# Projection tiles in strips, first rows between stores, last batch in quarters, last parts stored after the first scores

### What does this kernel compute?

```python
def layernorm(x): ...                      # over the last axis, eps 1e-5

def attn(x):
    xd = (x @ W_down).reshape(b, t, 16, 16)
    keys = einsum('bthk,hik->bthi', xd, tokeys) * 16 ** -0.25
    queries = einsum('bthk,hik->bthi', xd, toqueries) * 16 ** -0.25
    values = einsum('bthk,hik->bthi', xd, tovalues)
    a = softmax(einsum('bqhs,bkhs->bhqk', queries, keys))
    return einsum('bhqk,bkhs->bqhs', a, values).reshape(b, t, e) @ W_unify + b_unify

def ffn(x):
    xm = mix_kernel[0] * x[t-1] + mix_kernel[1] * x[t] + mix_kernel[2] * x[t+1]
    h = einsum('bsd,pdm->bspm', xm, W1) + b1
    paths = einsum('bspm,pmd->bspd', h, W2) + b2
    idx = argmax(tanh(xm @ Wo1 + bo1) @ Wo2 + bo2)
    return layernorm(x + paths[idx]) * gamma + beta

x = x + layernorm(attn(layernorm(x)))
x = x + layernorm(ffn(layernorm(x)))
```

### Which lines change?

The row loads of the first pair's first group are issued in four portions between the stores of batches 1 and 2. The last batch's stores are issued after the first scores are computed, behind the row loads of the second group; a branch taken only for large scores stores them earlier. VectorE waits for them before it first writes `comb`. Each early tile's product is computed as four strips of 32 output partitions. The last batch is finished in quarters of 256 rows, the last two partly together; work is divided anew between VectorE, GpSimd and the scalar engine, and its result is stored in four pieces.

```diff
-        def row_loads(eng, n, g, done, shift):
+        def row_loads(eng, n, g, done, shift, pairs=range(len(PART_PAIRS))):
...
-            for r, (qp, kp) in enumerate(PART_PAIRS):
+            for r in pairs:
+                qp, kp = PART_PAIRS[r]
                 eng.dma_start(qrows[g][r * S:(r + 1) * S, :, :], heads(0, qp)).then_inc(done, 16)
...
                               shift_d[bass.ds(n, 1), g].rearrange("n j r t -> (n r) j t")).then_inc(done, 16)
+        def by_quarter(q):
+            return HALVES * (B - 1) + q + 1
+        def quarter(q):
+            return slice(q * QT, (q + 1) * QT)
...
-            def store_parts(b):
+            def store_parts(b, c, done):
+                sp.wait_ge(l_ready, CHUNKS * b + c + 1)
+                for w in range(2):
+                    for r in range(PARTS):
+                        sp.dma_start(
+                            qk_d[w, r, bass.ds(U * b, U), :, c * CHUNK:(c + 1) * CHUNK].rearrange("u d t -> d u t"),
+                            parts[c][:, w * PARTS + r, :, :]).then_inc(done, 16)
+            fetched = {(1, 0): range(0, 1), (1, 1): range(1, 2), (2, 0): range(2, 4), (2, 1): range(4, 6)}
+            for b in range(B - 1):
                 for c in range(CHUNKS):
-                    sp.wait_ge(l_ready, CHUNKS * b + c + 1)
-                    for w in range(2):
-                        for r in range(PARTS):
-                            sp.dma_start(
-                                qk_d[w, r, bass.ds(U * b, U), :, c * CHUNK:(c + 1) * CHUNK].rearrange("u d t -> d u t"),
-                                parts[c][:, w * PARTS + r, :, :]).then_inc(parts_stored[c], 16)
-            store_parts(0)
-            store_parts(1)
-            for c in range(CHUNKS):
-                sp.wait_ge(parts_stored[c], 16 * 2 * PARTS)
-            row_loads(sp, 0, 0, rows_loaded[0], False)
-            with sp.Fori(2, B) as b:
-                store_parts(b)
-            row_loads(sp, 0, 1, rows_loaded[1], False)
-            for c in range(CHUNKS):
-                sp.wait_ge(parts_stored[c], 16 * 2 * PARTS * B)
+                    store_parts(b, c, parts_stored[c])
+                    if (b, c) == (1, 0):
+                        for k in range(CHUNKS):
+                            sp.wait_ge(parts_stored[k], 16 * 2 * PARTS)
+                    if (b, c) in fetched:
+                        row_loads(sp, 0, 0, rows_loaded[0], False, fetched[b, c])
             sp.wait_ge(shift_zeroed, 16)
...
             def row_maxima():
+                for c in range(CHUNKS):
+                    store_parts(B - 1, c, kept)
+                sp.wait_ge(kept, 16 * CHUNKS * 2 * PARTS)
+                for c in range(CHUNKS):
+                    sp.wait_ge(parts_stored[c], 16 * 2 * PARTS * (B - 1))
                 sp.wait_ge(rows_loaded[0], 16 * (ROW_DMAS - 1))
...
+            sp.wait_ge(scores_done, 1)
+            row_loads(sp, 0, 1, rows_loaded[1], False)
+            for c in range(CHUNKS):
+                store_parts(B - 1, c, parts_stored[c])
+            for c in range(CHUNKS):
+                sp.wait_ge(parts_stored[c], 16 * 2 * PARTS * B)
             def across(v, n):
...
-            with sp.Fori(0, B) as b:
+            with sp.Fori(0, B - 1) as b:
                 for h in range(HALVES):
...
                                  res[:, h * HT:(h + 1) * HT, :]).then_inc(stored[h], 16)
+            for q in range(QUARTERS):
+                if q == 0:
+                    sp.wait_ge(res_ready, by_quarter(q))
+                else:
+                    sp.wait_ge(last_quarter, q)
+                sp.dma_start(out_d[B - 1, :, quarter(q), :], res[:, quarter(q), :]).then_inc(stored[q // 2], 16)
             for h in range(HALVES):
-                sp.wait_ge(stored[h], 16 * (B + 1))
+                sp.wait_ge(stored[h], 16 * (B + 2))
...
                     residual(b - 1, 1)
-                half_root(ln_t, b, 0)
                 if not last:
+                    half_root(ln_t, b, 0)
                     layer_shift(b, 0)
...
                     inverse_root(ln_r, b + 2, every)
-                if last:
-                    half_root(ln_v, b, 0)
-                    residual(b, 0)
+            def quarter_shift(q):
+                inverse_root(ln_t, HALVES * (B - 1) + q, quarter(q))
+                pool.wait_ge(ln_t.rstd_ready, by_quarter(q))
+                pool.tensor_tensor(shift_t[:, quarter(q)], ln_t.mean[:, quarter(q)], ln_t.rstd[:, quarter(q)],
+                                   ALU.mult).then_inc(shift_t_ready, 1)
+            def quarter_beta(q):
+                pool.wait_ge(gamma_done, by_quarter(q))
+                part_ = tsb[:, quarter(q), :]
+                pool.tensor_tensor(part_, part_, bet[:, :, :].broadcast_to([P, QT, E]), ALU.add).then_inc(beta_done, 1)
+            def quarter_residual(q):
+                pool.wait_ge(w_ready, by_quarter(q))
+                part_ = res[:, quarter(q), :]
+                at = TILES * (B - 1) + q * QT
+                pool.tensor_tensor(part_, part_, xall[:, at:at + QT, :], ALU.add).then_inc(res_ready, 1)
...
                 sequence(b, b == 0, b == B - 1, b < B - 2)
-            half_root(ln_t, B - 1, 1)
-            half_root(ln_v, B - 1, 1)
-            residual(B - 1, 1)
+            quarter_shift(0)
+            quarter_shift(1)
+            quarter_beta(0)
+            quarter_shift(2)
+            quarter_beta(1)
+            inverse_root(ln_v, HALVES * (B - 1), quarter(0))
+            inverse_root(ln_t, HALVES * (B - 1) + 3, quarter(3))
+            inverse_root(ln_v, HALVES * (B - 1) + 1, quarter(1))
+            quarter_residual(0)
+            inverse_root(ln_v, HALVES * (B - 1) + 2, slice(2 * QT, 4 * QT))
...
                 sequence(b, b == 0, b == B - 1, b < B - 2)
-            last_norm(B - 1, 1)
+            def quarter_norm(q):
+                act.wait_ge(shift_t_ready, by_quarter(q))
+                for t in range(q * QT, (q + 1) * QT):
+                    ins = act.activation(tsb[:, t, :], tsb[:, t, :], ACT.Identity, bias=shift_t[:, t:t + 1],
+                                         scale=ln_t.rstd[:, t:t + 1])
+                ins.then_inc(normed, 1)
+            def quarter_result(q):
+                act.wait_ge(stored[q // 2], 16 * B)
+                act.wait_ge(shift_v_ready, by_quarter(q))
+                for t in range(q * QT, (q + 1) * QT):
+                    ins = act.activation(res[:, t, :], tsb[:, t, :], ACT.Identity, bias=shift_v[:, t:t + 1],
+                                         scale=ln_v.rstd[:, t:t + 1])
+                ins.then_inc(w_ready, 1)
+            for q in range(3):
+                quarter_norm(q)
+            for q in range(3):
+                quarter_result(q)
...
         def _(dve):
-            def statistics(ln, call, n, source, dynamic=False, sign=1.0):
+            def statistics(ln, call, n, source, dynamic=False, sign=1.0, taken=None):
...
                     dve.wait_ge(ln.var_ready, call)
+                if taken is None:
+                    taken = call
                 dve.wait_ge(ln.step, LEVELS * call + 2)
...
                 if later:
-                    dve.wait_ge(ln.rstd_ready, call)
+                    dve.wait_ge(ln.rstd_ready, taken)
                 dve.wait_ge(ln.step, LEVELS * call + 3)
...
             def turn_back(n):
+                if n == 0:
+                    for c in range(CHUNKS):
+                        dve.wait_ge(parts_stored[c], 16 * 2 * PARTS * B)
                 dve.wait_ge(scaled_done, GROUPS * (n + 1))
                 dve.transpose(comb[:, bass.ds(n, 1), :].rearrange("p n t -> p (n t)"), num[:, :]).then_inc(comb_ready, 1)
-            for c in range(CHUNKS):
-                dve.wait_ge(parts_stored[c], 16 * 2 * PARTS * B)
...
                 statistics(ln_t, HALVES * b + h, slice(h * HT, (h + 1) * HT), lambda t: tsb[:, t, :],
-                           sign=1.0 if b == B - 1 else -1.0)
-            def scaled(b, h):
-                dve.wait_ge(ln_t.rstd_ready, HALVES * b + h + 1)
-                for t in range(h * HT, (h + 1) * HT):
-                    ins = dve.scalar_tensor_tensor(tsb[:, t, :], tsb[:, t, :], ln_t.mean[:, t:t + 1], gam[:, 0, :],
-                                                   ALU.subtract, ALU.mult)
-                link(ins)
-            def shifted(b, h):
-                for t in range(h * HT, (h + 1) * HT):
-                    ins = dve.scalar_tensor_tensor(tsb[:, t, :], tsb[:, t, :], ln_t.rstd[:, t:t + 1], bet[:, 0, :],
-                                                   ALU.mult, ALU.add)
-                link(ins)
+                           sign=-1.0)
...
             def scaled_stats(b, h):
-                if b < B - 1:
-                    dve.wait_ge(beta_done, HALVES * b + h + 1)
+                dve.wait_ge(beta_done, HALVES * b + h + 1)
                 statistics(ln_v, HALVES * b + h, slice(h * HT, (h + 1) * HT), lambda t: tsb[:, t, :])
...
```

(89 more changed lines are left out.)

### Where does the old version spend its time?

One profiled execution on the slowest core, in us unless ns is written; L12 is line 12 of the kernel. 1 busy time (PEld: TensorE's weight loads), 2 busy tenths in 40 slices (PEclk: granted clock), 3 DMA queues, 4 the chain that ended last, 5 costly groups with the idle time before them and its releaser, 6 DMA issues.

```text
span 828.6 us, 17754 instructions
## 1 busy us (share of the span) xinstructions
PE 741.6 (90%) x7200; PEld 343.8 (41%) x7200; DVE 308.3 (37%) x710; ACT 627.7 (76%) x803; POOL 137.9 (17%) x146
## 2 busy tenths in 40 slices
PE   3887489999999999999999999999999987999870
PEld 2444233333333333333333333333374845656360
DVE  6798611011011011103041011034164679575774
ACT  3777389999999999999999998989835463553411
POOL 6344230000000000001000000000100334441333
PEclk9999789999999999999999999999999998999995
DMA  4549484276357256236336336240000000001011
GB/s 147 179 153 215 165 148 65 22 99 77 64 53 91 37 56 79 39 42 78 43 39 78 42 39 78 35 46 2 2 0 1 1 1 26 26 1 51 2 51 51
DMA packets 43953, 50.20 MB, mean 61 GB/s; under 512 B 9333, under 2 KB 31294, under 8 KB 43878
## 3 DMA queue, kind: packets, MB, share of 16 engines
q1 hardware_dynamic: 42470, 48.55, 34.3%
q10 hardware_dynamic: 1408, 0.57, 0.3%
HBM read 31.93 MB, written 17.17 MB: 59 GB/s over the span
## 4 chain that ended last, share of the span: by engine, by line
PE 69%; DVE 14%; issue 6%; ACT 5%; DMA 2%; POOL 1%; SPq 1%; DVEq 0%; POOLq 0%; ACTq 0%
PE psum L1376 26%; PE psum L1357 25%; PE psum L1510 5%; PE psum L1483 3%; ACT region L677 3%; DVE region L1063 2%; PE psum L1456 2%; PE psum L1391 2%; DMA qk_parts<-comb 2%; PE psum L1281 2%; DVE comb L858 1%; DVE ln_v_stats L808 1%; DVE amax L863 1%; DVE vall L1098 1%; PE psum L1433 1%
## 5 line engine op out<-in xcount | busy, mean ns | idle before, releaser
L677 ACT ACTIVATE region<-psum 128x1024 f32<-128x1024 f32 x512 | 471.6, 1119 | 25.7 <-PE psum L1357 25.7
L1357 PE MATMUL psum<-region 99*32 99x512 bf16 x4096 | 273.4, 381 | 9.2 <-issue 8.9
L1376 PE MATMUL psum<-region 128*32 128x512 f32 x2048 | 271.9, 598 | 2.2 <-ACT region L677 1.0
L1357 PEld LDWEIGHTS psum<-region 99*32 99x32 bf16 x4096 | 118.4, 96 | 215.4 <-issue 151.9
L972 DVE STREAM_TRANSPOSE region<-psum 128x512 f32<-128x512 f32 x32 | 22.9, 717 | 400.5 <-PE psum L1376 400.4
L1376 PEld LDWEIGHTS psum<-region 128*32 128x32 f32 x2048 | 55.5, 109 | 86.5 <-ACT region L677 55.6
L515 POOL COPY region<-vall 128x512 f32<-128x512 f32 x16 | 11.8, 741 | 394.4 <-PE psum L1376 394.4
L1510 PE MATMUL psum<-w,vall 128*128 128x256 f32 x320 | 70.9, 380 | 0.0
L1483 PE MATMUL psum<-region,w 128*128 128x512 f32 x128 | 61.5, 603 | 5.3 <-DVE vall L1098 5.3
L1510 PEld LDWEIGHTS psum<-w,vall 128*128 128x128 f32 x320 | 60.6, 190 | 10.6 <-issue 2.4
L758 ACT ACTIVATE region<-region,shift_v,ln_v_rstd 128x256 f32<-128x256 f32 x32 | 16.6, 590 | 56.1 <-DVE shift_v L1147 56.1
(11 more groups left out here) (150 smaller groups left out, 627.3 us busy)
## 6 DMA issues: line engine op xcount, KB each, us to landing
region<-qk_parts SPq DMA_DIRECT2D x192, 128.0 KB
qk_parts<-comb SPq DMA_DIRECT2D x48, 256.0 KB, 3.2
xall<-in_L_attn_x SPq DMA_DIRECT2D x8, 512.0 KB, 4.0
out<-region SPq DMA_DIRECT2D x8, 512.0 KB, 3.0
w<-in_L_ffn_W SPq DMA_DIRECT2D x1, 512.0 KB
w<-in_L_ffn_W SPq DMA_DIRECT2D x2, 256.0 KB
shift_parts<-zeros SPq DMA_DIRECT2D x1, 384.0 KB, 2.4
region<-shift_parts SPq DMA_DIRECT2D x14, 24.0 KB
```

What stands on the lines that cost most here:

```text
L677: act.activation(probs[:, s % PROBS, :], bank(2 * SLOT[s], 2), ACT.Exp, scale=SCALE).then_inc(exp_done, 1)
L1357: ins = pe.matmul(bank(2 * SLOT[s] + c)[strip:strip + 32, :], krows[g][0:ROWS, j, kt * P + strip:kt * P + strip + 32], qrows[g][0:ROWS, j, ...
L1376: ins = pe.matmul(bank(6 + c)[j * 32:(j + 1) * 32, :], vst[g][:, kt, j, :], probs[:, (m * JH + j) % PROBS, c * CHUNK:(c + 1) * CHUNK], sta ...
```

### How long did it take before?

| | us |
|---|---|
| median of 3 runs (lowest, highest) | 826.81 (824.47, 828.55) |
| the profiled execution's own time | 830.5 |
| its span in the profile | 828.6 |
| PE busy | 741.6 (90%) |
| ACT busy | 627.7 (76%) |
| DVE busy | 308.3 (37%) |
| POOL busy | 137.9 (17%) |

### What did the forecast say?

Prediction: projection stalls on stores behind row loads, TensorE and the scalar engine are both full in attention, and VectorE sets the tail's end. 826.8 - 7 - 4 - 4 = 812 us, range 806 to 819 us.

### Did it help?

Faster: a run takes 2.4% less time than it did.

The changed kernel takes 806.91 us (median of 4 runs, 805.26 to 808.91) against 826.66 us of the kernel before (median of 4 runs, 824.47 to 828.55). The ratio is 0.9763, with a 95% interval of 0.973 to 0.9796: 19.8 us less. The profiled execution took 808.91 us, with a span of 807.1 us.

What follows compares the result with a forecast made beforehand.

Steps and rivals of the forecast that it cites:

- The order of the DMAs: Projection: row loads spread between stores remove most of a 4.64 us scalar-engine wait and 3.0 us of slower products; 7 us less.
- the deferred last stores: Last batch's stores moved under attention, which has over 60 us before it needs their buffer; no gain counted.
- The feared route to a slower kernel: Attention: 4.5 MB of DMA under first scores starves instruction fetch, losing 10 us; with 8 us tail loss, 838 us; slower 0.03.
- The strips: Attention: strips remove the array-shape change around sixteen projection tiles, an estimated 0.25 us each; 4 us less.
- The tail: Last batch: quarters start statistics earlier and halve the last addition, activations and store, but add small rounds; net 4 us less.

### Why was the forecast right in its direction and short in two sizes?

The kernel became 19.8 us faster (826.66 to 806.91 us); the forecast was 812 us, 15 us less, in a range of 806 to 819 us. There are three separate causes of about equal size: slow row loads no longer stand in one piece ahead of the stores that free a buffer, the projection tiles inside attention no longer change the shape of TensorE's array, and the last batch ends in quarters. Undone one at a time, each beside a kernel of 806.75 us that does all three without deferring the last stores: old order of the DMAs 813.58 us (6.8 us), whole tiles 813.56 us (6.8 us), last batch in halves 813.0 us (6.3 us). They sum to 19.9 us; against 825.46 us of the kernel before on that chip, all three together gave 18.7 us. So, to about 1 us, they neither overlap nor hide one another.

**The order of the DMAs: 7 us forecast, 6.8 us found by the medians, 5.9 and 7.4 us in the traces.** The forecast held that batch 2's stores waited behind twelve row loads in the same queue, and that the scalar engine, which needs their buffer, and TensorE behind it waited with them. Windows of the kernel before (length, busy time and count of PE, PEld, DVE, ACT and POOL, then granted clock, DMA share, GB/s) show how slow those loads are:

```profile
68.00:80.00 12.00, 10.24 (x42) 5.65 (x41) 11.28 (x19) 9.00 (x18) 4.41 (x6) 1.00 1.08 129
80.00:84.40 4.40, 1.85 (x11) 1.08 (x9) 0.00 (x0) 0.00 (x0) 0.00 (x0) 1.00 1.09 382
87.50:94.40 6.90, 6.72 (x8) 2.50 (x8) 5.11 (x3) 0.68 (x3) 1.75 (x3) 0.55 0.14 48
```

From 68 to 80 us the DMA engines are busy throughout yet move 129 GB/s: loads into 16 partitions each. The stores behind them, into DRAM from 128 partitions, run at 382 GB/s, and the first six land near 84.4 us. The Trainium skill, page "SBUF — State Buffer", section "Door 1: The DMA port swizzle (why `[64,N]` ≈ `[32,N]`)", gives 104 GB/s for a transfer of 1 MiB that reaches 16 partitions and 328 GB/s for one that reaches 128. The trace agrees in kind, with 129 and 382 GB/s over queued transfers of 128 and 256 KB; no run here varied the number of partitions alone. The scalar engine waited 4.64 us, TensorE idled 5.74 us, and its granted clock over the next products was 0.55: the lower of its two levels, 1.2 GHz, for nearly all of the stretch. They took 6.72 us in place of 3.70 us. After the change the wait is 0 and the products take 3.70 us; the first scores start at 99.09 us in place of 106.45 us. With the old order put back the wait (4.78 us) and slow products (5.47 us, at a granted clock of 0.67) returned together, and the first scores came at 105.08 us, 5.9 us later than the 99.23 us of the kernel it stands beside. The lower clock is the whole price of these products: 3.70 us divided by 0.55 and by 0.67 gives 6.7 and 5.5 us. It followed an idle of TensorE of 5.74 and 5.87 us; after the 1.76 us that are left in the changed kernel the clock is 1.00. With all twelve loads moved as one piece behind the next stores, the wait only moved one chunk on, to 5.49 us. So a later place alone does not pay. What pays is the spreading, in which no store stands behind more than four of the slow loads; it also starts the first four of them before 66.3 us, two of them at 55.8 us where the first was issued at 64.77 us before, and no run separates the two.

The forecast gave nothing to the deferred last stores, and that holds: with them back in the projection the kernel takes 806.75 us. The feared route to a slower kernel, DMA traffic under the first scores starving TensorE, did not show: the changed kernel has one wait of 0.26 us, before its seventh exponential, and the four other kernels with deferred stores (whole tiles, last batch in halves, loads in one piece but later, strips of 64) have none there.

**The strips: 4 us forecast, 5.1 to 7 us found. This is the first step that was sized too small.** The forecast took 0.25 us a tile for the change of array shape, from products that fill 32 columns of TensorE's array to one that fills 128 and back; it was an estimate without a row of its own. The scalar engine's waits behind tiles fell from 0.84, 0.97 and 0.85 us to 0.52, 0.65 and 0.53 us, 0.32 us a tile, 5.1 us for 16. With whole tiles the tile's first weights are not loaded until the products before it end (0.84 us of idle load path); with strips of the same 32 partitions as the work on both sides, they are loaded while the products run (0.30 us). Strips of 64 are late by the same 0.84 us and save 0.04 us only. The Trainium skill, page "TensorEngine Tiling (Array Packing)", section "Tiling Modes", says that changing the tiling mode drains TensorE. The three traces agree: weights of another width are loaded only as the products before them end.

What the forecast had no term for are odd stalls of TensorE in the middle of a group of scores, with no releaser in the trace. Timeline of the kernel before, 514 to 519 us:

```profile
515.52 0.39 PE L1357 MATMUL psum<-region 99*32 99x512 bf16 x2
517.29 1.04 PE L1357 MATMUL psum<-region 99*32 99x512 bf16 x14 [1.38 <-issue]
...
517.94 1.94 ACT L677 ACTIVATE region<-psum 128x1024 f32<-128x1024 f32 x2 [1.52 <-PE psum L1357]
```

TensorE stops for 1.38 us between two of sixteen score products and the scalar engine then waits 1.52 us. There were 3.4 us of such waits before, 1.8 us with whole tiles put back, 0.9 us in the changed kernel (0.26 us of it before the seventh exponential) and none in the five other kernels with strips, of 32 or 64. With whole tiles put back attention took 487.5 us, 7.2 us more than the 480.3 us of the kernel it stands beside: 5.1 us behind tiles and 1.8 us of such stalls. From the kernel before to the changed one, their 2.5 us less and the tiles' 5.1 us make 7.6 of the 7.9 us by which attention shrank. Each figure is from one profiled execution. The stalls go mostly, not only, with whole tiles; what they are was not tested and stays open.

**The tail: 4 us forecast, 5.3 us found. This is the second step that was sized too small.** From the start of TensorE's last 80 products to the end it took 43.4 us in both kernels with halves and 38.1 or 38.2 us in all six with quarters, so the number is solid in the traces, though the medians put it at 6.3 us. Timeline of the kernel before, 785 to 829 us:

```profile
820.20 0.16 DVE L1147 TENSOR_TENSOR shift_v<-shift_v,shift_y 128x4 f32<-128x4 f32 x1
820.46 2.08 ACT L758 ACTIVATE region<-region,shift_v,ln_v_rstd 128x256 f32<-128x256 f32 x4 [12.32 <-DVE shift_v L1147]
822.71 2.34 POOL L543 TENSOR_TENSOR region<-region,xall 128x1024 f32<-128x1024 f32 x1 [2.74 <-ACT region L758]
```

Windows of the whole tail, before and after (columns as above), show what VectorE does in it:

```profile
785.20:828.60 43.40, 17.43 (x81) 15.01 (x79) 26.27 (x83) 6.23 (x12) 14.41 (x9) 0.75 0.14 49
769.00:807.10 38.10, 17.43 (x81) 15.01 (x79) 29.10 (x103) 8.52 (x16) 16.03 (x16) 0.79 0.16 56
```

Its work grew from 26.27 to 29.10 us, twenty operations more, while its idle time fell from 17.1 to 9.0 us: it ends earlier because it waits less, though it does more. Counted from the start of TensorE's last products, the last batch's final shift was ready after 35.2 us (820.36 - 785.20) and is now after 32.4 us (801.44 - 769.00): 2.7 us from quarters and the new division of the work together, which no run separates, in spite of the extra rounds of small operations. From there the last addition took 4.7 us to end (825.05 us), through four activations and a GpSimd addition of 2.34 us on half a batch, and now takes 2.6 us (804.03 us), with the last sums on VectorE: 2.1 us. The last store ends 3.1 us later instead of 3.5 us. The forecast gave one net figure for all of these and priced none by itself, so which of them it had too small cannot be told from it. That it came near was partly luck, as were the 4 us for the strips.

**The mixture** between attention and the tail took 185.4 to 188.3 us in eight executions, one of each kernel; of the 21.5 us between the two spans 1.0 us lies in it and is not credited to the change.

### What carries over to other kernels?

Where a queue serves slow loads (few partitions) and stores that free a buffer, put only a few of the loads ahead of each store: here two or four did, and moving the block of loads whole merely moved the wait. An idle stretch costs more than its length where large products follow it at the lower clock. Where small products must be slipped between products that use a slice of the array, cut them to the same slice, even if that means four times as many instructions. In a tail that one engine bounds, halve the last piece, but count the chain behind its last statistic (activations, addition, store) as a term of its own, since that is where half of the gain was.

### What did the runs show of the hardware?

The same count of columns costs TensorE's neighbours differently by shape alone: a wait of 0.84 us behind a tile of four 128-wide products, 0.79 us behind eight 64-wide ones, 0.52 us behind sixteen 32-wide ones, which take 1.13, 1.08 and 1.04 us. Doubling the width from 32 to 64 loses nearly all that 32 gains. All this is between products 32 wide; other neighbours were not tried.

TensorE's granted clock was 0.55 and 0.67 over eight products after 5.74 and 5.87 us of idle, which took 6.72 and 5.47 us, and 1.00 after 1.76 us of idle, when they took 3.70 us. It is also 0.50 over the first 6 us of scores in the changed kernel, after 5.39 us of idle.

VectorE is held up by GpSimd where both work on SBUF: after the change two VectorE operations took 1.89 us beside a GpSimd addition of 1.51 us (they start at 794.61 and 794.71 us), where the two of the same size just before took 0.88 us. That overlap costs about 1 us in the new tail. It is not the only one: at 773.23 us a VectorE operation on 4 elements a partition took 2.31 us beside a GpSimd addition of 2.35 us, and both ended at 775.5 us; its like took 0.15 us at 801.09 us.
